# Eight layer norms cut into groups of four tiles, with the normalisation divided between two engines

### What does this kernel compute?

```python
def _layernorm(x, axis=-1, eps=1e-05):
    m = jnp.mean(x, axis=axis, keepdims=True)
    v = jnp.var(x, axis=axis, keepdims=True)
    return (x - m) / jnp.sqrt(v + eps)

x = x + gat0(layernorm(x), adj)      # graph attention
x = x + moe0(layernorm(x))           # 8 experts, top 2
x = x + gat1(layernorm(x), adj)
x = x + mamba(layernorm(x))
x = x + sage(layernorm(x), adj)      # neighbour mean
x = x + moe2(layernorm(x))
x = x + gat3(layernorm(x), adj)
x = x + slice_attention(layernorm(x))
```

### What does the change do?

A norm is done in four groups of four tiles. DVE takes statistics of a group, then normalises two tiles of the group before it; ACT takes a square root for each group and normalises the other two tiles, as x times rstd plus a shift that DVE computes. ACT's copies to hT come one or two groups later. A group waits only for the updates of its own tiles. x is loaded by four transfers on four semaphores. In the first norm the attention setup now comes ahead of the statistics.

```diff
+        def norm_stats(dve, n, c):
+            norm_ready(dve, n, c)
+            for i in range(4 * c, 4 * c + 4):
                 dve.bn_stats(stats[:, i, :], x[:, i, :]).then_inc(S("stats"), 1)
-            for i in range(NT):
+            for i in range(4 * c, 4 * c + 4):
                 dve.wait_ge(S("stats"), NT * n + i + 1)
                 dve.bn_aggr(mean_var[:, i, :], stats[:, i, :]).then_inc(S("mean_var"), 1)
+
+        def norm_rstd(dve, n, c):
+            tiles = slice(4 * c, 4 * c + 4)
+            dve.wait_ge(S("std"), NG * n + c + 1)
+            dve.reciprocal(rstd[:, tiles], std[:, tiles]).then_inc(S("rstd"), 1)
+            dve.wait_ge(S("rstd"), NG * n + c + 1)
+            dve.scalar_tensor_tensor(shift[:, tiles], mean_var[:, tiles, 0], -1.0, rstd[:, tiles],
+                                     ALU.mult, ALU.mult).then_inc(S("shift"), 1)
+
+        def norm_half(dve, n, c):
+            norm_rstd(dve, n, c)
+            for i in range(4 * c, 4 * c + 2):
+                dve.tensor_scalar(norm_rows(n)[:, i, :], x[:, i, :], mean_var[:, i, 0:1], rstd[:, i:i + 1],
+                                  ALU.subtract, ALU.mult).then_inc(S("h_rows"), 1)
+
+        def norm_vector(dve, n):
             if n == 0:
                 gat_setup_vector(dve)
-            dve.wait_ge(S("std"), n + 1)
-            dve.reciprocal(rstd[:, :], std[:, :]).then_inc(S("rstd"), 1)
-            dve.wait_ge(S("rstd"), n + 1)
-            for i in range(NT):
-                dve.tensor_scalar(norm_rows(n)[:, i, :], x[:, i, :], mean_var[:, i, 0:1], rstd[:, i:i + 1],
-                                  ALU.subtract, ALU.mult).then_inc(S("h_rows"), 1)
+            norm_stats(dve, n, 0)
+            for c in range(1, NG):
+                norm_stats(dve, n, c)
+                norm_half(dve, n, c - 1)
+            norm_half(dve, n, NG - 1)
+
+        def norm_std(act, n, c):
+            tiles = slice(4 * c, 4 * c + 4)
+            act.wait_ge(S("mean_var"), NT * n + 4 * (c + 1))
+            act.activation(std[:, tiles], mean_var[:, tiles, 1], ACT.Sqrt, bias=EPS).then_inc(S("std"), 1)
+
+        def norm_other_half(act, n, c):
+            act.wait_ge(S("shift"), NG * n + c + 1)
+            for i in range(4 * c + 2, 4 * c + 4):
+                act.activation(norm_rows(n)[:, i, :], x[:, i, :], ACT.Identity, bias=shift[:, i:i + 1],
+                               scale=rstd[:, i:i + 1]).then_inc(S("h_rows_act"), 1)
+
+        def norm_turned(act, n, c):
+            act.wait_ge(S("h_turned"), NT * n + 4 * (c + 1))
+            act.copy(hT[:, c * 512:(c + 1) * 512], ps[:, 6 + c % 2, :]).then_inc(S("hT"), 1)
 
         def norm_scalar(act, n):
-            act.wait_ge(S("mean_var"), NT * (n + 1))
-            act.activation(std[:, :], mean_var[:, :, 1], ACT.Sqrt, bias=EPS).then_inc(S("std"), 1)
-            for g in range(NG):
-                act.wait_ge(S("h_turned"), NT * n + 4 * (g + 1))
-                act.copy(hT[:, g * 512:(g + 1) * 512], ps[:, 6 + g % 2, :]).then_inc(S("hT"), 1)
+            norm_std(act, n, 0)
+            for c in range(1, NG):
+                norm_std(act, n, c)
+                norm_other_half(act, n, c - 1)
+                if c >= 2:
+                    norm_turned(act, n, c - 2)
+            norm_other_half(act, n, NG - 1)
+            norm_turned(act, n, NG - 2)
+            norm_turned(act, n, NG - 1)
...
-            sp.dma_start(x[:, :, :], t["x"].rearrange("(i p) d -> p i d", p=P)).then_inc(S("x_updates"), 16)
+            x_in = t["x"].rearrange("(i p) d -> p i d", p=P)
+            for c in range(NG):
+                sp.dma_start(x[:, 4 * c:4 * c + 4, :], x_in[:, 4 * c:4 * c + 4, :]).then_inc(S(f"x_in{c}"), 16)
```

### What does the profiler show before the change?

The page is one execution under the profiler, slowest core; times in us unless marked ns, Lnnn a source line. Parts: engine busy times, 40 slices in busy tenths (PEclk is TensorE's granted clock), DMA queues, the critical chain, the costliest instruction groups (busy, mean ns, idle before and its releaser), DMA issues.

```text
span 1110.7 us, 15723 instructions
## 1 busy us (share of the span) xinstructions
PE 915.0 (82%) x4930; PEld 711.2 (64%) x4930; DVE 825.6 (74%) x1479; ACT 501.6 (45%) x798; POOL 188.8 (17%) x169
## 2 busy tenths in 40 slices
PE   5795999978956988785979999999769989666568
PEld 3795777747953544443547777777449989633347
DVE  4897898956668766857366999999675789888541
ACT  1553688825526344421004888888426400243220
POOL 0001023100002644421020111130001000036500
PEclk9898899988978778866987999999889999779767
DMA  4583132100000000001001111210000000220001
GB/s 135 189 292 100 62 124 94 48 1 0 0 1 0 1 0 0 0 1 38 1 0 42 58 57 64 106 57 12 1 1 0 0 1 0 66 83 0 1 1 38
DMA packets 23059, 46.49 MB, mean 42 GB/s; under 512 B 5264, under 2 KB 17056, under 8 KB 18912
## 3 DMA queue, kind: packets, MB, share of 16 engines
q1 hardware_dynamic: 23024, 46.06, 12.1%
HBM read 44.87 MB, written 1.18 MB: 41 GB/s over the span
## 4 chain that ended last, share of the span: by engine, by line
PE 64%; DVE 22%; issue 7%; ACT 4%; DMA 1%; POOL 1%; DVEq 0%; ACTq 0%; SPq 0%; POOLq 0%
PE ps L370 21%; PE ps L624 15%; PE ps L1297 4%; DVE h_parts L791 3%; PE ps L291 3%; DVE big L801 2%; PE ps L325 2%; DVE stats L265 2%; PE ps L1497 1%; DVE big L1177 1%; PE ps L985 1%; PE ps L916 1%; PE ps L329 1%; PE ps L1289 1%; PE ps L980 1%
## 5 line engine op out<-in xcount | busy, mean ns | idle before, releaser
L370 PE MATMUL ps<-G,big 128*128 x2048 | 235.0, 279 | 4.2 <-DVE big L491 3.4
L370 PEld LDWEIGHTS ps<-G,big 128*128 128x128 f32 x2048 | 234.3, 195 | 6.1 <-issue 6.1
L624 PE MATMUL ps<-hT_parts,w_parts 128*128 128x512 f32 x576 | 166.8, 401 | 4.3 <-POOL w_parts L823 3.3
L624 PE MATMUL ps<-h_parts,w_parts 128*128 128x512 f32 x576 | 164.0, 395 | 6.3 <-DVE h_parts L791 6.0
L801 DVE TENSOR_TENSOR big<-big 128x512 f32<-128x512 f32 x192 | 140.7, 736 | 11.9 <-ACT big L712 9.5
L791 DVE TENSOR_TENSOR h_parts<-big,h_parts 128x512 fp32r<-128x512 f32 x192 | 147.2, 767 | 1.2
L491 DVE SCALAR_TENSOR_TENSOR big<-big,adjT 128x2048 f32<-128x2048 f32 x48 | 109.9, 2292 | 46.2 <-PE ps L370 38.7
L712 ACT ACTIVATE big<-ps,b_T 128x512 f32<-128x512 f32 x192 | 131.1, 686 | 18.8 <-PE ps L624 15.8
L705 ACT CAST h_parts<-big 128x512 fp32r<-128x512 f32 x192 | 118.4, 616 | 34.6 <-DVE big L801 33.9
L624 PEld LDWEIGHTS ps<-hT_parts,w_parts 128*128 128x128 f32 x576 | 110.8, 194 | 31.8 <-ACT big L712 4.4
L624 PEld LDWEIGHTS ps<-h_parts,w_parts 128*128 128x128 f32 x576 | 107.2, 188 | 35.9 <-DVE h_parts L791 12.0
(11 more groups left out here) (306 smaller groups left out, 1298.1 us busy)
## 6 DMA issues: line engine op xcount, KB each, us to landing
big<-in_adjT SPq DMA_DIRECT2D x16, 1024.0 KB, 4.8
big<-comb_L SPq DMA_DIRECT2D x14, 1024.0 KB, 4.8
expert_in<-in_L_ffn_W SPq DMA_DIRECT2D x16, 256.0 KB, 5.1
adjT<-in_L_hyinT SPq DMA_DIRECT2D x1, 2336.0 KB, 10.1
expert_in<-in_L_ffn_W SPq DMA_DIRECT2D x16, 128.0 KB, 4.4
adjT<-in_L_hyoutT SPq DMA_DIRECT2D x1, 1024.0 KB, 5.0
out<-x SPq DMA_DIRECT2D x4, 256.0 KB, 2.3
expert_in<-in_L_wx SPq DMA_DIRECT2D x1, 256.0 KB, 3.3
```

The lines of the kernel that those rows point to most:

```text
L370: mm = pe.matmul(ps[:, i // TPB, (i % TPB) * VC:(i % TPB + 1) * VC], PR[:, b, i * P:(i + 1) * P], G[:, sign, bass.ds(jj * 2 + b, 1), :], s ...
L624: mm = pe.matmul(out, w[p], xs[q], start=flags["first"] and step == 0, stop=flags["first"] and step == 2, skip_group_check=not flags["first"])
```

### How long did it take before?

| what | us |
|---|---|
| time, median of 3 runs | 1115.27 (1113.12 to 1124.46) |
| span of the profiled execution | 1110.7 |
| PE busy | 915.0 (82%) |
| DVE busy | 825.6 (74%) |
| ACT busy | 501.6 (45%) |
| share of the chain that ended last: PE, DVE, ACT | 64%, 22%, 4% |
| first norm: first statistic starts, last transpose ends | 7.26, 18.21 |
| third norm: first statistic starts, last transpose ends | 229.58, 239.13 |
| granted PE clock from 229 to 240 us | 0.59 of full speed |

### What was expected?

The prediction took a norm as a serial stretch with DVE setting nearly all of it. First norm +4.8, seven norms -3.5, moe2 -1 gave +0.3 us, so 1115.6 us, range 1107 to 1123; within 1% 0.84.

### What happened to the run time?

The kernel needs nearly the same time, 0.48% more.

The changed kernel took 1119.51 us (median of 20 runs, 1115.91 to 1125.22), the kernel before 1113.76 us in as many runs beside it. The ratio is 1.0048, with a 95% interval of 1.0031 to 1.0065: slower by 5.4 us, with 3.5 to 7.2 us inside the interval. 1115.6 us had been forecast.

What follows compares the result with a forecast made beforehand.

Steps and rivals of the forecast that it cites:

- The first norm loses 4.8 us: First norm: attention setup ahead of statistics starts them at 14.0 instead of 7.26; last transpose at 23.0 instead of 18.2.
- The step that failed: Attention setup in the first norm: three more transfers at about 0.43 us push the last weight from 9.68 to 11.0.
- 0.5 us gained in each of seven norms: Norms after the first: about 9.0 us to the last transpose instead of 9.55, so 3.5 us over seven.
- The copy used as a price: ScalarE's last tiles in a norm: about 0.3 us each, priced by a copy of the same size.
- 1 us more in the norm of moe2, since DVE has GpSimd beside it: Norm of moe2: with GpSimd working beside DVE, the change may give 1 us more than the 0.5 a norm.
- the handoff that the forecast had named as the way to a slower kernel: DVE stalls on ScalarE's square roots and handoffs, 0.4 us more in 32 groups, 13 us: 1128 us; over 1% slower 0.07.
- A faster end: TensorE's clock, 0.59 over that norm, would need to rise because fed earlier; faster by over 1% had chance 0.09.
- The sum forecast: Whole kernel: 4.8 lost in the first norm, minus 3.5 over seven norms, minus 1 in moe2, gives +0.3 us.

### Why the forecast of no change within 1% held, and where its sum was off

The forecast was 1115.6 us, 0.3 us over the 1115.27 us known for the kernel before; measured was a ratio of 1.0048 (1.0031 to 1.0065), 5.4 us slower and inside the range of 1107 to 1123 us. **The main cause is the new order in the first norm: the setup of the graph attention, which waits for weights until 9.65 us, now stands ahead of DVE's statistics.** With the setup alone moved ahead in the kernel before, the ratio was 1.0039 (1.0020 to 1.0058), 4.3 us; with the statistics put back ahead of the setup in the changed kernel, it fell from 1.0048 to 1.0013 (0.9988 to 1.0038), 3.9 us. The rest of the change comes to about nothing in time: with the whole first norm as before and the other seven in groups the ratio was 1.0006 (0.9985 to 1.0027). Two larger things cancel in that rest, read from profiles and not from times: four norms got 3.0 us shorter together, and the expert block behind the second norm took 5 to 6 us longer, at a lower PE clock.

Point by point:

- **"The first norm loses 4.8 us": right in cause, too large in size.** Its last transpose ends at 21.38 us instead of 18.21, 3.2 us later. The step that failed is the weights: three more transfers were to push the last weight from 9.68 to 11.0 us, but it was issued at 7.24 us instead of 7.47 and used at 9.65. The four transfers of x took 2.10 us to issue where the one had taken 0.89, and the next transfer then 0.50 us where it had taken 1.89. Behind the weights the forecast was nearly right: products and setup took 2.9 us where 3.0 was forecast, the norm 8.79 where 9.0 was.

- **"0.5 us gained in each of seven norms": too small in four, which gained 0.76 us, and wrong in sign in three.** The third, fourth, fifth and seventh norm fell from 9.55 to 8.79 us. Reciprocal, shift and their waits took about 0.26 us a group where 0.4 was forecast. ACT's half was mis-sized the other way, two tiles in 0.88 us instead of 0.6, and it stands behind a copy at the end, so ACT and PE are busy for 1.4 us after DVE is through, where 0.95 was forecast. The Trainium skill's page "ScalarE: Activation LUTs", section "What ACT_TABLE_LOAD costs", gives an activation with a bias pointer about 280 ns plus 0.833 ns an element, 93 ns more for a second pointer, and an overlap of 93 ns; for two tiles of 128 that comes to about 0.87 us as an estimate, and the trace's 0.88 agrees. The copy used as a price had no such pointers.

- **"1 us more in the norm of moe2, since DVE has GpSimd beside it": wrong in sign.** That norm grew from 11.76 to 12.07 us. Before, 4.4 of GpSimd's 7.3 us of work fell beside the statistics and what followed them up to the first normalisation, and the sixteen normalisations took 6.40 us instead of 4.19 beside the rest. Now DVE's normalisations of the first two groups come early and all meet GpSimd (start us, us, engine, line, operation):

```profile
581.34 1.54 DVE L296 TENSOR_SCALAR big<-x,mean_var,rstd 128x128 f32<-128x128 f32 x2
...
584.63 2.04 DVE L296 TENSOR_SCALAR big<-x,mean_var,rstd 128x128 f32<-128x128 f32 x2
...
587.91 0.60 DVE L296 TENSOR_SCALAR big<-x,mean_var,rstd 128x128 f32<-128x128 f32 x2
```

  The pair costs 1.54 and 2.04 us beside GpSimd and 0.60 alone, while the statistics cost 0.84 to 0.86 us a group either way. In moe0 the first pair took 1.28 us, and that norm went from 9.55 to 9.69. The Trainium skill's page "SBUF — State Buffer", section "Who interferes with whom", says that a `tensor_scalar` can enter a mode that takes the port pair shared with GpSimd, and that one of the two then waits for the other's whole instruction; the rows above agree, with 0.9 to 1.4 us of waiting in a pair.

- **The norm of the slice block was counted as a gain of 0.5 and lost 0.6 us.** PE has the block's weight products first there and turns the first group only at 978.86 us. ACT's copy of that group stands ahead of its last square root, and DVE waits for the root:

```profile
978.86 4.18 PE L343 MATMUL ps<-ident,G 128*128 128x128 f32 x16
979.96 0.59 ACT L321 COPY hT<-ps 128x512 f32<-128x512 f32 x1 [3.54 <-PE ps L343]
980.44 0.21 ACT L311 ACTIVATE std<-mean_var 128x4 f32<-128x4 f32 x1
...
980.68 0.18 DVE L288 RECIPROCAL rstd<-std 128x4 f32<-128x4 f32 x1 [2.82 <-ACT std L311]
```

  This is the handoff that the forecast had named as the way to a slower kernel; it happened in one norm of eight.

- **The clock was named, with the wrong sign.** A faster end was to come from PE being fed earlier. In fact it did not rise: over the third norm it was 0.56 against 0.57. The transposes now come in pieces of up to eight with idle time between, and the gate products behind the second norm ran at a granted clock of 0.50 and took 6.83 us in every profile with that norm in groups and PE unfed (three kernels). They took 3.72, 3.73 and 3.89 us, near full clock, with the norm in its old form, but 6.83 again with the old form and a table load on its path, so that the transposes began 1.5 us later in the norm. From the second norm to the third the four kernels at half clock took 119.5 to 120.7 us, the three near full clock 114.7 to 116.5. With PE fed by products of zeros through the norms the gate products took 4.60 us and the changed kernel's ratio fell from 1.0048 to 1.0007 (0.9991 to 1.0023). So PE's work in the norms matters, but what exactly decides the clock behind the second one stays open, with one profile of each kernel. The score products behind the first norm took 5.5 to 5.6 us in three kernels that normalise it in groups and 3.65 to 4.5 in five that don't. In the changed kernel they begin at half of their later pace, and the clock is not on record there, so that it was the clock is likely and not shown. Of the 1.4 us that they lost against the kernel before, the rest of the attention block made up 1.06.

In sum, by profile: 3.5 us were lost up to the second norm, nearly all in the first one, and 6.0 between the second norm and the third; 2.0 were gained in the seven norms. That makes 7.5 us between two executions whose spans differ by 9.2; the times show 3.5 to 7.2. The sum forecast was near zero because the loss of the first norm was set at 4.8, the gains of the others at 4.5, and PE's slower products were missing. So the forecast held by the width of its range, 16 us, and not by its sum. Whether the six norms from the third on gain anything in time stays open: with only those in groups the ratio was 0.9994 (0.9972 to 1.0015).

### What carries over to other kernels?

When a loop is rewritten, look at where its special case of the first pass comes to stand: work that waits for a late transfer, put ahead of work whose data are already there, cost 4.3 us by itself, more than the 3.0 that the rewrite gave in the four norms where it worked. Price the stretch behind the one that gets shorter as well: behind the second norm, whose transposes had been cut into pieces, the gate products ran at half clock and took 3.1 us longer, four times the 0.76 us that was saved in a norm elsewhere. Before moving work of DVE to an earlier time, see whether GpSimd runs there; the same pair of instructions took 0.60 us alone and up to 2.04 beside it.

### What did the runs show of the hardware?

In the first norms of two kernels ACT's square root raised its semaphore by four, and there the wait for its input stood on the table load ahead of it; in the same norms of the others it raised it by one, and the load ran ahead of the wait. In one second norm this put 1.28 us of loading onto the path. Between the two kernels that differ only in how the norms' semaphores are raised the ratio went from 1.0064 (1.0039 to 1.0088) to 0.9994 (0.9972 to 1.0015), far more than the load. By profile the second norm took 1.7 us less in the later one, and the stretch from it to the third norm, whose gate products ran near full clock, 5.1 us less.

PE can be busy without a break and stay at half clock: in the changed kernel it worked through all of the 11.75 us behind the second norm at a granted clock of 0.50, and in the kernel before the first 3.68 us of the same products ran at 0.95.
